# Second attention phase of an eight-phase kernel: probabilities scaled instead of results, values held stationary, and the last dispatch window placed behind the last result

## What was changed

In the second attention the probabilities are multiplied by the reciprocal denominator before they are turned, so the division of the result is dropped. In the weighted values the values become the stationary side and the turned probabilities the moving one, so that the result comes out with features on the partitions; the eight transposes of it are dropped, and ScalarE copies it out of its PSUM tile, adding the null value as a bias of each partition. That replaces the added row that was computed in a setup and put in by one matmul with `top_row` per tile. The rows of the output weights are put in another order to match. In all three attentions the window of tile 31 (`FIRST_LATE`) is run behind the last result instead of ahead of it, and no scatters are issued in steps 30 and 31. `front` of the second experts block goes from 3 to 4.

```diff
-    LAST_WINDOW = TILES + 4
+    FIRST_LATE, LAST_WINDOW = TILES - 1, TILES + 4
...
         if i % 2 == 1 and 0 <= (i - 3) // 2 < self.batches:
-            if i >= TILES:
+            if i >= self.FIRST_LATE:
                 pe.wait_ge(self.done["logits_here"], self.at["logits_here"] + (i - 3) // 2)
...
     def after_pe(self, pe):
-        for i in range(TILES, self.LAST_WINDOW):
+        for i in range(self.FIRST_LATE, self.LAST_WINDOW):
             self.window_pe(pe, i)
...
-        for i in self.scatter_ready(j, most):
+        for i in self.scatter_ready(j, most if j < TILES - 2 else 0):
             self.scatter(pool, i)
...
                 pe.wait_ge(done["add_step"], at["add_step"] + ADD_STEPS * (i - 1) + 1)
-                dispatch.window_pe(pe, i)
+                if i < dispatch.FIRST_LATE:
+                    dispatch.window_pe(pe, i)
...
     fills = []
     for j in range(-3, TILES + 1):
-        fills += [("probs", j, 0), ("probs", j, 1), ("result", j - 1, 0), ("result", j - 1, 1),
+        fills += [("probs", j, 0), ("probs", j, 1),
                   ("keys", j + 2, 0), ("keys", j + 2, 1), ("query", j + 2, 0), ("query", j + 2, 1), ("x", j + 3, 0)]
...
-        inv = sb("inv", [P, 2, 2, PAIRS1])
+        inv = sb("inv", [P, 2, PAIRS1])
         pt = sb("pt", [P, PAIRS1, P])
-        o_sb = sb("o_sb", [P, PAIRS1, 2, HD1])
-        ot = sb("ot", [P, PAIRS1, P])
-        row = sb("row", [P, D])
...
+        o_ps = vo_ps[:, :, :, :].rearrange("p h c d -> p h (c d)")
...
             def turn_p(j, half):
-                pe.wait_ge(done["exped"], at["exped"] + 2 * j + 2)
+                pe.wait_ge(done["p_scaled"], at["p_scaled"] + 2 * j + half + 1)
...
-                pe.wait_ge(done["o_ready"], at["o_ready"] + 2 * (i - 2) + b + 1)
+                pe.wait_ge(done["ot_ready"], at["ot_ready"] + 2 * (i - 2) + b + 1)
...
-            def turn_o(i, half):
-                pe.wait_ge(done["o_ready"], at["o_ready"] + 2 * i + 2)
-                bank_free("result", i, half)
-                for c in range(HALF):
-                    mm = nc.tensor.transpose(bank_of("result", i, half)[:, c * P:(c + 1) * P],
-                                             o_sb[:, half * HALF + c, :, :], core.ident[:, :])
-                mm.then_inc(done["filled"], 1)
...
             def weigh_v(j):
                 pe.wait_ge(*emptied("probs", j, 1))
                 pe.wait_ge(done["v_ready"], at["v_ready"] + 2 * min(j + 2, TILES))
-                pe.wait_ge(done["o_ready"], at["o_ready"] + 2 * j)
-                for c in range(PAIRS1):
-                    for h in range(2):
-                        rows = slice(h * S, (h + 1) * S)
-                        for b in range(2):
-                            cols = slice(b * S, (b + 1) * S)
-                            mm = mmul(vo_ps[cols, h, c, :], pt[rows, c, cols], v_sb[rows, j % 2, b, c, :],
-                                      start=True, stop=True)
+                pe.wait_ge(done["ot_ready"], at["ot_ready"] + 2 * j)
+                for m in range(HALF):
+                    for b in range(2):
+                        for c in (2 * m, 2 * m + 1):
+                            for h in range(2):
+                                rows, half = slice(h * S, (h + 1) * S), h ^ (c % 2)
+                                cols = slice(b * S, (b + 1) * S)
+                                to = slice(m * P + b * S, m * P + (b + 1) * S)
+                                mm = mmul(o_ps[half * S:(half + 1) * S, h, to], v_sb[rows, j % 2, b, c, :],
+                                          pt[rows, c, cols], start=True, stop=True)
                 mm.then_inc(done["pv_done"], 1)
 
             def final(i):
                 pe.wait_ge(done["add_step"], at["add_step"] + Y_STEPS * (i - 1) + 1)
-                dispatch.window_pe(pe, i)
+                if i < dispatch.FIRST_LATE:
+                    dispatch.window_pe(pe, i)
                 y = y_ps[:, 0:D]
-                mmul(y, core.top_row[:, :], row[:, :], start=True, stop=False)
-                for c in range(PAIRS1):
-                    if c % HALF == 0:
-                        pe.wait_ge(*emptied("result", i, c // HALF))
-                    mm = mmul(y, ot[:, c, :], io["w_o"][:, c, :], start=False, stop=(c == PAIRS1 - 1))
+                for h in range(2):
+                    pe.wait_ge(done["ot_ready"], at["ot_ready"] + 2 * i + h + 1)
+                    for m in range(HALF):
+                        mm = mmul(y, ot[:, i % 2, h, m, :], io["w_o"][:, h * HALF + m, :], start=(h + m == 0),
+                                  stop=(h * HALF + m == PAIRS1 - 1))
                 mm.then_inc(done["final"], 1)
...
-            for c in range(PAIRS1):
-                mm = mmul(y_ps[0:1, 0:D], io["null_v"], io["w_o"][:, c, :], start=(c == 0), stop=(c == PAIRS1 - 1))
-            mm.then_inc(done["setup"], 1)
-            pe.wait_ge(done["cleared"], at["cleared"] + 1)
...
-                if tile(j - 1):
-                    turn_o(j - 1, 0)
-                    turn_o(j - 1, 1)
...
-            def ot_out(i, half):
-                act_eng.wait_ge(*filled("result", i, half))
-                act_eng.wait_ge(done["final"], at["final"] + i)
-                A.activation(ot[:, half_of(half), :], bank_of("result", i, half), ACT.Copy)\
-                    .then_inc(done["emptied"], 1)
+            def ot_out(i, h):
+                act_eng.wait_ge(done["pv_done"], at["pv_done"] + i + 1)
+                act_eng.wait_ge(done["final"], at["final"] + i - 1)
+                A.activation(ot[:, i % 2, h, :, :].rearrange("p m t -> p (m t)"), o_ps[:, h, :], ACT.Identity,
+                             bias=io["null_v"]).then_inc(done["ot_ready"], 1)
...
+                if tile(j - 1):
+                    ot_out(j - 1, 0)
+                    ot_out(j - 1, 1)
...
-                V.reciprocal(inv[:, i % 2, :, :], den[:, :, :]).then_inc(done["inv_ready"], 1)
-
-            def scale_o(j):
-                dve.wait_ge(done["pv_done"], at["pv_done"] + j + 1)
-                dve.wait_ge(done["inv_ready"], at["inv_ready"] + j + 1)
-                dve.wait_ge(*filled("result", j - 1, 1))
-                for h in range(2):
-                    V.tensor_tensor(o_sb[:, :, h, :], vo_ps[:, h, :, :],
-                                    inv[:, j % 2, h, :].unsqueeze(2).broadcast_to([P, PAIRS1, HD1]), ALU.mult)\
-                        .then_inc(done["o_ready"], 1)
+                dve.wait_ge(done["p_scaled"], at["p_scaled"] + 2 * i)
+                V.reciprocal(inv[:, :, :], den[:, :, :]).then_inc(done["inv_ready"], 1)
+
+            def scale_p(i):
+                dve.wait_ge(done["inv_ready"], at["inv_ready"] + i + 1)
+                for half in range(2):
+                    part = probs[:, half_of(half), :, :]
+                    V.tensor_tensor(part, part, inv[:, :, half_of(half)].rearrange("p h c -> p c h").unsqueeze(3)
+                                    .broadcast_to([P, HALF, 2, S]), ALU.mult).then_inc(done["p_scaled"], 1)
...
-                dispatch.window_dve(dve, i)
+                if i < dispatch.FIRST_LATE:
+                    dispatch.window_dve(dve, i)
...
-                dispatch.behind_window_dve(dve, i)
+                if i < dispatch.FIRST_LATE:
+                    dispatch.behind_window_dve(dve, i)
...
-            V.tensor_scalar(io["null_k"], io["null_k"], -1.0, None, ALU.mult)
-            Link(dve, core.setup_step, core.setup_steps)(V.memset(row[:, :], 0.0))
-            dve.wait_ge(done["setup"], at["setup"] + 1)
-            V.tensor_copy(row[0:1, :], y_ps[0:1, 0:D]).then_inc(done["cleared"], 1)
+            V.tensor_scalar(io["null_k"], io["null_k"], -1.0, None, ALU.mult).then_inc(done["cleared"], 1)
...
                     sums(j + 1)
-                if tile(j):
-                    scale_o(j)
+                    scale_p(j + 1)
...
-L1_FFN = Experts("l1f", 176, ACT.Silu, top=2, gated=True, shared=352, front=3, gathered_here=3)
...
+    w_o = a["L1_xattn_Wout"].reshape(HALF, 2, 2, HD1, D)
+    w_o = np.stack([w_o[:, [0, 1], [0, 0]], w_o[:, [1, 0], [1, 1]]])
+    out["l1a_w_o"] = halves(w_o.reshape(-1, D))
```

More of the change, by code:

```diff
@@ L1247 @@
 ATTENTION_SIGNALS = {
-    "PE": ("filled", "x_turned", "projected", "v_projected", "scored", "p_turned", "pv_done", "final", "setup"),
+    "PE": ("filled", "x_turned", "projected", "v_projected", "scored", "p_turned", "pv_done", "final"),
     "ACT": ("emptied", "xt_ready", "exped", "pt_ready", "ot_ready", "qt_ready", "null_ready"),
-    "DVE": ("v_ready", "den_ready", "inv_ready", "lowest", "normed", "proj_read", "shifted", "o_ready", "updated",
+    "DVE": ("v_ready", "den_ready", "inv_ready", "lowest", "normed", "proj_read", "shifted", "p_scaled", "o_ready", "updated",
             "cleared", "soft_step", "o_step", "add_step", "k_ready", "y_stats", "y_step"),
@@ L1680, in l1_attention @@
         den = sb("den", [P, 2, PAIRS1])
-        inv = sb("inv", [P, 2, 2, PAIRS1])
```

(22 more changed lines are left out.)

## The program it belongs to

```python
def _L1_xattn_ref(x, context, Wq, Wkv, null_kv, Wout, ln_scale, ln_bias):
    q = _split_heads(jnp.einsum('bnd,df->bnf', x, Wq))
    k, v = jnp.split(jnp.einsum('bmc,cf->bmf', context, Wkv), 2, axis=-1)
    k, v = (_split_heads(k), _split_heads(v))
    nk = jnp.broadcast_to(null_kv[0], (b, HEADS, 1, DH))
    nv = jnp.broadcast_to(null_kv[1], (b, HEADS, 1, DH))
    k = jnp.concatenate((nk, k), axis=-2)
    v = jnp.concatenate((nv, v), axis=-2)
    attn = jax.nn.softmax(jnp.einsum('bhid,bhjd->bhij', q * scale, k), axis=-1)
    out = jnp.einsum('bhij,bhjd->bhid', attn, v)
    out = jnp.einsum('bnf,fd->bnd', out.transpose(0, 2, 1, 3).reshape(b, -1, INNER), Wout)
    mu, var = jnp.mean(out, axis=-1, keepdims=True), jnp.var(out, axis=-1, keepdims=True)
    return (out - mu) * jax.lax.rsqrt(var + EPS) * ln_scale + ln_bias

x = x + _L0_xattn_ref(...); x = x + _L0_ffn_ref(...)
x = x + _L1_xattn_ref(_layernorm(x), ctx_2048, ...); x = x + _L1_ffn_ref(_layernorm(x), ...)
x = x + _L2_xattn_ref(...); x = x + _L2_ffn_ref(...)
x = x + _L3_xattn_ref(...); x = x + _L3_ffn_ref(...)
```

## Baseline

| what | value |
|---|---|
| time, median of 3 (lowest to highest) | 1765.02 us (1762.16 to 1765.84) |
| profiled execution: its own time / its span | 1764.12 us / 1762.3 us |
| busy share of the span: PE, DVE, ACT, POOL | 79%, 60%, 43%, 35% |
| granted TensorE clock, mean over the span | 0.893 of full |
| turned results, L1769 PE | 256 matmul records, median 273 ns |
| scaled results, L1988 DVE | 64 instructions, 684 ns each, 41.1 us |
| scatters, L247 POOL | 192 instructions, 986 ns each |
| key projection, L1779 PE | 1024 records, 122.5 us |

### Profiler output for the unedited kernel

The page is one execution under the profiler, slowest core; times in us unless marked ns, Lnnn a source line. Parts: engine busy times, 40 slices in busy tenths (PEclk is TensorE's granted clock), DMA queues, the critical chain, the costliest instruction groups (busy, mean ns, idle before and its releaser), DMA issues. The chain is left out here.

```text
span 1762.3 us, 48545 instructions
## 1 busy us (share of the span) xinstructions
PE 1399.1 (79%) x17186; PEld 1176.7 (67%) x17186; DVE 1065.4 (60%) x3173; ACT 764.5 (43%) x2096; POOL 616.7 (35%) x853
## 2 busy tenths in 40 slices
PE   5899388799999999999489973534992999995570
PEld 4787378677778777887369843534991777774560
DVE  4788442256666666657537666752555999984322
ACT  2556154344343433343026515422442888883230
POOL 1465400312222432422430067572007456435006
PEclk9999599899999999999699995666996999996895
DMA  9930111210000100000013335211322211110123
GB/s 337 377 112 15 40 45 43 76 62 15 16 11 15 33 21 10 29 14 8 16 59 101 88 72 176 59 53 55 96 80 56 86 39 46 33 27 25 56 63 95
DMA packets 126074, 117.19 MB, mean 67 GB/s; under 512 B 23824, under 2 KB 114832, under 8 KB 124560
## 3 DMA queue, kind: packets, MB, share of 16 engines
q1 hardware_dynamic: 111104, 87.71, 15.8%
q0 software_dynamic: 12288, 25.19, 4.9%
q10 hardware_dynamic: 2448, 1.19, 0.3%
HBM read 67.61 MB, written 46.42 MB: 65 GB/s over the span
## 5 line engine op out<-in xcount | busy, mean ns | idle before, releaser
L247 POOL DMA_INDIRECT slots<-rows,dest x192 | 189.4, 986 | 79.3 <-issue 53.3
L1779 PE MATMUL l1a_t_ps<-l1a_ctx,s_l1a_w_k 128*128 128x128 f32 x1024 | 122.5, 279 | 0.0
L1779 PEld LDWEIGHTS l1a_t_ps<-l1a_ctx,s_l1a_w_k 128*128 128x128 f32 x1024 | 119.7, 196 | 1.6 <-issue 1.6
L1761 PE MATMUL l1a_vo_ps<-s_l1a_w_v,l1a_ctx 128*64 128x512 f32 x512 | 116.9, 598 | 0.0
L503 POOL DMA_INDIRECT l3a_y_back<-answers,back x64 | 64.2, 1004 | 135.7 <-DMA answers<-y_sb 119.7
L2684 ACT ACTIVATE l3a_probs<-l3a_s_ps,l3a_least 128x128 f32<-128x128 f32 x384 | 102.6, 408 | 1.9 <-DVE l3a_least L2757 1.9
L1988 DVE TENSOR_TENSOR l1a_o_sb<-l1a_vo_ps,l1a_inv 128x512 f32<-128x512 f32 x64 | 41.1, 684 | 90.1 <-PE l1a_vo_ps L1801 89.9
L2577 PEld LDWEIGHTS l3a_t_ps<-ident,l3a_probs 128*128 128x128 f32 x512 | 60.8, 149 | 36.2 <-issue 21.0
L2677 ACT ACTIVATE l3a_pt<-l3a_t_ps 128x512 f32<-128x512 f32 x128 | 71.3, 609 | 27.2 <-PE l3a_t_ps L2577 26.0
L2757 DVE TENSOR_REDUCE l3a_least<-l3a_s_ps 128x8 f32<-128x1024 f32 x64 | 74.7, 1210 | 9.0 <-PE l3a_s_ps L2590 8.9
L2577 PE MATMUL l3a_t_ps<-ident,l3a_probs 128*128 128x128 f32 x512 | 74.2, 290 | 6.2 <-DVE l3a_v_all L2773 5.3
(11 more groups left out here) (473 smaller groups left out, 3853.0 us busy)
## 6 DMA issues: line engine op xcount, KB each, us to landing
slots<-l0a_zeros SPq DMA_DIRECT2D x8, 2112.0 KB, 13.7
xs<-slots SPq DMA_DIRECT2D x220, 64.0 KB, 1.8
answers<-y_sb SPq DMA_DIRECT2D x52, 256.0 KB, 2.3
l0a_ctx<-in_ctx_t SPq DMA_DIRECT2D x32, 128.0 KB, 7.4
l1a_ctx<-in_ctx_t SPq DMA_DIRECT2D x32, 128.0 KB
l2d_ctx<-in_ctx_tok SPq DMA_DIRECT2D x8, 512.0 KB, 4.5
slots<-rows,dest POOLq DMA_INDIRECT x192, 2.2
l3a_v_all<-in_l3a_ctx_v SPq DMA_DIRECT2D x64, 36.0 KB
```

Of the source, the lines that this page charges most:

```text
L247: core.nc.gpsimd.indirect_dma_start(core.slots[:, :], bass.IndirectOffsetOnAxis(ap=core.dest[:, k, i:i + 1], axis=0), self.rows[:, b % ROW ...
L1761: mm = mmul(vo_ps[h * S:(h + 1) * S, b, :, :], ctx_sb[:, i % SLOTS, half, b * S:(b + 1) * S], io["w_v"][:, half, h * 512:(h + 1) * 512], s ...
L1779: mm = mmul(bank_of("keys", i, half)[:, c * P:(c + 1) * P], io["w_k"][:, part, col:col + P], ctx_sb[:, i % SLOTS, part, :], start=(part == ...
```

## Forecast, written ahead of the run

The prediction took TensorE to set the pace in the second attention's tiles (busy 483.38 of 484 us). Its terms, 39.7 - 2 + 2 + 1 = 41 us off, gave 1724 us, 8 times in 10 between 1713 and 1739.

## Measured

Run time went down by 1.6%.

The changed kernel takes 1732.97 us (median of 4, 1731.33 to 1737.83) against 1763.59 us before (median of 4): a ratio of 0.9837, 95% interval 0.9817 to 0.9857, 30.6 us less by the medians. The forecast was 1724 us. The profiled execution took 1731.33 us, with a span of 1729.5 us, 32.8 us less than before.

A forecast was written before the change was run, and what follows sets the result against it.

The forecast's parts named there:

- the term of the tiles: Second attention, TensorE: transposes and added row go, 1.24 us a tile over 32 tiles, 39.7 us off.
- two small terms: VectorE in the three second-attention tiles that rank experts, 2 us lost; ends of the three attention phases, 2 + 1 us gained.
- The weighted values keep their time: Second attention, weighted values on TensorE: still 32 products of 64 by 64 by 64, time put down as unchanged.
- strongest rival: Reordered weighted values lose overlap, about 1.2 us more per tile; longer scatter queue costs some 10 us: 1775 us; slower 0.03.
- 1.24 us a tile: Second attention, TensorE: eight turned results 0.93 us and added row 0.31 us, both go from each tile.
- 32 tiles: Second attention: the 1.24 us saving counted for all 32 tiles, 39.7 us.
- 2 us lost to VectorE in the tiles that rank: Second attention: scaling ahead of turning the probabilities finds about no spare VectorE time in three expert-ranking tiles; 2 us off the gain.
- 3 us won at the three ends: Second attention's end: 2 us net from earlier end, longer scatter queue and fourth shared group; other two phases' ends: 1 us.

## Review

### Why the prediction was right in its cause and 9 us off in its size

The kernel became 1.6% faster because TensorE, busy without a gap through the tiles of the second attention, no longer turns the result (8 transposes a tile) and no longer adds the row of the null value. A tile takes 1.05 us less (14.88 instead of 15.94 us), and from the first to the last tile's scores 30.6 us fall away, 452.5 instead of 483.1 us. With this part of the change alone (the loop part) the kernel took 1734.49 us, ratio 0.9824 (0.9798 to 0.9851), as fast as the whole change; with the other part alone (the dispatch part: the window of tile 31 behind the last result, no scatters in steps 30 and 31, a fourth shared group in front) it took 1763.85 us, ratio 1.0002 (0.9986 to 1.0019). The forecast named this cause, and with 1724 us (1713 to 1739) it overstated the gain: 41 us against about 31. Almost all of that lies in the term of the tiles, 39.7 us where 30.5 came off. Its two small terms, 2 us lost and 3 us won, both came to about nothing; that they nearly cancel is luck.

**The weighted values keep their time: right.** The forecast put the exchanged operands down as free, and named as its strongest rival that they lose their overlap. They take 1.09 us a tile after (667.95 to 669.04 us) and 1.10 us before:

```profile
662.39 1.16 PE L1801 MATMUL l1a_vo_ps<-l1a_v_sb,l1a_pt 64*64 64x64 f32 x64
663.49 0.61 PE L270 MATMUL l1a_y_ps<-s_l1f_w_router,shared_t 128*128 128x8 f32 x4
```

**1.24 us a tile: mis-sized, it is 1.05 us.** The forecast read 0.93 us for the transposes (671.95 to 672.88 us) and 0.31 us for the row (663.95 to 664.26 us) from one step's start to the next step's. About 0.1 us of each did not go away with the step: it is time in which weights are loaded that had not been loaded ahead, and the step that comes next inherits it. Before, the loads of these steps (PEld), and the query projection (L1788) that ends the time of the key projection (L1779), read:

```profile
664.15 1.87 PEld L1813 LDWEIGHTS l1a_y_ps<-s_l1a_w_o,l1a_ot 128*128 128x128 f32 x16
...
671.95 0.86 PEld L1769 LDWEIGHTS l1a_t_ps<-ident,l1a_o_sb 128*128 128x128 f32 x8 [0.81 <-issue]
...
672.77 3.65 PEld L1779 LDWEIGHTS l1a_t_ps<-l1a_ctx,s_l1a_w_k 128*128 128x128 f32 x32
...
676.45 1.95 PE L1788 MATMUL l1a_t_ps<-l1a_xt,s_l1a_w_q 128*128 128x128 f32 x16
```

The first load of the transposes begins with their first matmul, at 671.95 us, after 0.81 us in which nothing was loaded, at the end of the value projection; the key projection's begins at 672.77 us, 0.11 us ahead of its matmuls at 672.88. With the transposes gone, the key projection is the step behind the value projection: its load and its matmuls both begin at 662.40 us, it has the idle 0.81 us, and it takes 3.67 us (662.40 to 666.07) instead of 3.57 (672.88 to 676.45). Over the tiles, the idle time of the weight loads at this place keeps its sum and only changes its line, first before, then after (total us, times, longest):

```profile
PEld l1a_t_ps L1769 <- issue: 24.3, 30, 0.8
```
```profile
PEld l1a_t_ps L1775 <- issue: 24.3, 30, 0.8
```

The row's share was measured by itself: with the row alone taken out of the kernel before, which leaves the null value's share out of the result, a tile takes 0.22 us less, not 0.31, and the output projection grows from 1.78 us (664.26 to 666.04) to 1.87 us, as it does in the changed kernel. Its first load then starts 0.03 us ahead of its matmuls (655.48 against 655.51 us), where behind the row it had started 0.11 us ahead (664.15 against 664.26). That is the case behind the router's logits, which the forecast read; behind the turning of rows, in the next tile, the row took 0.23 us from start to start (680.14 to 680.37 us) and left nothing behind. So the row is worth 0.22 us. The transposes were not taken out by themselves; by difference they are worth 1.05 - 0.22 = 0.83 us, which is also the 0.93 us read less the 0.10 us by which the key projection grew. The Trainium skill says in "TensorE: Matmul & The Clock Gate", section "Back-to-back issue gap", that in a stream of loads and matmuls the spacing is set by both; the trace agrees, for a start-to-start time here held about 0.1 us of load.

**32 tiles: miscounted, it is 29 distances.** The first two of the 31 distances between tiles had no transposes of a result in them (10.99 and 12.60 us before, 10.98 and 12.61 after). The transposes of the last three results fall behind the last scores (830.73, 836.00 and 840.71 us), where TensorE waits for others: from the last scores to the first work of the third attention it took 227.4 us before and 227.9 us with the loop part alone. 29 x 1.05 = 30.5 us, where the forecast had 39.7.

**2 us lost to VectorE in the tiles that rank: did not happen.** The forecast thought that scaling ahead of the turning would have no room there. The distances that hold ranks fall by 1.05 us like the others (16.11 to 15.06 us). In most tiles the scaled probabilities are ready some 4.5 us before they are turned, much as the forecast had read; in the three that rank they are still ready 1.4 to 1.6 us before. In one of these VectorE's row below ends at 656.41 us, and the matmuls (L1753) start at 657.79.

```profile
655.12 1.29 DVE L1980 TENSOR_TENSOR l1a_probs<-l1a_probs,l1a_inv 128x512 f32<-128x512 f32 x2
```

**3 us won at the three ends: nothing was won.** With the dispatch part alone the ratio to before was 1.0002, and its interval leaves room for 2.5 us at most. The forecast saw that the phase ends about 7 us sooner and that more scatters follow, and counted a small gain. The first half came true: with the dispatch part alone, the last ranks of the second attention come 7.8 us sooner after the last scores. But the routed slots are loaded only when all scatters have landed, and those go one by one through GpSimd, one every 1.26 us (0.96 us and 0.30 us to the next). Behind the last tile of the second attention 28 of them are sent instead of 20, because steps 30 and 31 send none. In the profiled executions before, after and with either part alone, the first slots are turned 8.6 to 9.4 us after the start of the last scatter, in all three attentions: the end of this queue sets them, and earlier ranks alone do not move it. With the scatters of steps 30 and 31 sent as before and everything else changed, the kernel took 1720.87 us, ratio to before 0.9747 (0.9719 to 0.9774) instead of 0.9837, and the 7.63 us that TensorE waited for slots in the block behind the second attention were gone. Against the kernel with the loop part alone that is 1734.49 - 1720.87 = 13.6 us, so the earlier result with a fourth shared group is worth something, and holding scatters back spent it. In the first and the last attention, where no shared group was added, the slots came 3.2 and 3.1 us sooner after the last scores than with the loop part alone. Holding back does end the second phase sooner, by 3.5 us up to the first scatter of the next block, but the eight scatters that it adds there cost 10.1 us.

The Trainium skill says in "Perfetto Trace Analysis", section "Optimization Strategy", that a kernel can have several regimes with another most-contended engine in each. The trace agrees in what TensorE waits for: in the tiles it is busy for 450.40 of 452 us, and behind them GpSimd's scatters run back to back from 834.34 to 869.5 us and TensorE then waits 7.63 us for the slots. Busy time alone does not show it, for in that stretch of 35.16 us TensorE is busy for 33.66 us with the shared groups and GpSimd for 26.93 us.

The profiled execution of the changed kernel reaches the first scores of the second attention 4.6 us sooner than that of the kernel before (338.3 against 342.9 us), and this is not the change. The difference lies between the third and the eleventh tile of the first attention, where both kernels have the same steps; from there to its last scores the distances agree within 0.02 us. The kernel before without its row, which has the same code up to there, reached the second attention at 338.5 us. The dropped setup of the row does not show either: from the first routed slots of the first experts to the first scores of the second attention it took 129.4 to 130.2 us in the three kernels without that setup and 128.2 to 129.7 us in the three with it.

What stays open: how the gain that holding back spent divides between the window placed behind the last result and the fourth shared group in the second attention, for neither was run without the other.

### What to carry to other kernels

When TensorE is saturated, work taken off it comes off the end, but count it by the distance of two tiles and not by the gap from one step's start to the next: here 0.1 us of weight load stayed where it was and passed to whichever step came next. Count the tiles too: work at the two ends of a pipeline need not lie on the path. Where the next block waits for a queue of transfers on another engine, count the transfers left behind the last tile first; here an earlier result paid only when it did not add to that queue. A change of two parts is worth running by halves: here one half made all of the gain, and a single condition in the other hid 12 us more.

### What the runs showed of the hardware that had not been expected

In the kernel before, the key projection's first weight load of 128 columns started 0.11 us ahead of its own first matmul (672.77 against 672.88 us), behind full 128x128 steps. Behind the value projection, whose matmuls use 128 rows by 64 columns of the array with 512 columns streamed, a first load of the same size started no sooner than its matmul, whichever step it belonged to (both at 671.95 us before and at 662.40 us after). Behind the weighted values, whose matmuls use 64 rows by 64 columns, the router's first load did not start ahead either (both at 663.49 us). The Trainium skill says in "TensorE: Matmul & The Clock Gate", section "The mechanism", that a load is pulled ahead of running matmuls when it targets a row group that does not conflict, or the background weight buffer, and then, in a list, that it overlaps only where the row group differs. Here loads started ahead among steps that all use the 128 rows, which fits the first sentence and not the second. Why the load behind the value projection did not start ahead was not tested.

The output projection of one tile, the same 16 records, took 2.03 us in the changed kernel for the last tile but one, at a granted clock of 1.00 (803 to 806 us after the span's start), and 3.68 us for the last tile, at 0.54 (808.3 to 812 us), which is near the lower of TensorE's two levels, 1.2 of 2.4 GHz. Between the two TensorE had stood idle for 2.43 us.
